# A graph network on one core: edge fields taken within the first selection, and sums that begin with the node values

## The diff under test

The loop over the rows goes. Row buffers become four (two of them in `AGG`), and each group's rows are loaded once: within the first selection, ScalarE takes the fields of group g+2, TensorE turns its parts, ScalarE writes them to DRAM, and SyncE loads them back. The shifts of a batch's block are no longer a table on all partitions: a table by batch is made once by a product with `chosen`, written to DRAM, and broadcast for each group. Targets are found on VectorE within the selection. In the two passes that sum by source, `AGG` begins as a copy of `H`, made by GpSimd, where it was cleared and `H` added later; the square of `dinv` is made once, so that one product with it takes the place of two.

```diff
@@ sync
-            def load_rows(i, s):
-                sp.dma_start(rows[s]..., rows_v[:, ds(i * RING + s * GB, GB), :]).then_inc(s_rows[s], 16)
+            def load_rows(g):
+                wait_past(sp, s_z, GB * (g - 3))
+                sp.dma_start(rows[g % 4].rearrange("p t k c -> p t (k c)"), rows_v[:, g * GB:(g + 1) * GB, :]).then_inc(s_rows[g % 4], 16)
+                wait_past(sp, s_found, g - 3)
+                sp.dma_start(shift[g % 4].rearrange("p a b -> p (a b)"), shift_dram[g * GB:(g + 1) * GB, :].rearrange("t b -> (t b)")
+                             .unsqueeze(0).to_broadcast([128, GB * NBX])).then_inc(s_rows[g % 4], 16)
...
-            rounds(sp, PAIRS, load_fields)
+            for g in range(2):
+                load_rows(g)
+            sp.wait_ge(s_value, 1)
+            load_rows(2)
...
                 if q == 0:
+                    for g in range(GROUPS):
+                        sp.wait_ge(s_gdram[g % 2], 16 * (g // 2 + 1))
+                        wait_past(sp, s_sel, GB * (g - 1))
+                        load_parts(g // 2, g % 2)
+                        if g + 3 < GROUPS:
+                            load_rows(g + 3)
@@ gpsimd
+                if q == 0:
+                    pool.memset(AGG, 0.0).then_inc(s_cleared, 1)
+                if d == SRC:
+                    pool.wait_ge(s_whole, q + 1)
+                    pool.tensor_copy(AGG, H).then_inc(s_cleared, 1)
+                pool.wait_ge(s_cleared, q + 1)
...
-                    pool.memset(AGG, 0.0).then_inc(s_cleared, 1)
+                    if PASSES[q + 1][0] == DST:
+                        pool.memset(AGG, 0.0).then_inc(s_cleared, 1)
@@ scalar
-            rounds(act, PAIRS, take_fields)
-            write_parts(SRC, 1)
             copy_parts(0, X)
+            act.wait_ge(s_const, 17)
+            take_fields(0)
+            take_fields(1)
+            write_group(0)
+            write_group(1)
...
-                    rounds(act, PAIRS, note_units)
+                    for t in range(BATCHES):
+                        g = t // GB + 2
+                        if t % GB == 0 and g < GROUPS:
+                            take_fields(g)
+                        if t % GB == 3 and g < GROUPS:
+                            write_group(g)
+                        add_degrees(t)
+                        note_unit(t)
@@ tensor
+            for k, (a, b) in enumerate(CHUNKS):
+                m = pe.matmul(bank[5][0:b - a, k * NB:(k + 1) * NB], chosen[:, a:b], run[:, :], start=True, stop=True)
...
+                        if kind == "edge" and t % GB == 1 and t // GB + 2 < GROUPS:
+                            turn_group(t // GB + 2)
@@ vector
+            def find_shifts(g):
+                cols = slice(g * GB, (g + 1) * GB)
+                dve.wait_ge(s_rows[g % 4], 32 * (g // 4 + 1))
+                for j in range(GB):
+                    v.scalar_tensor_tensor(shift[g % 4][:, j, :], lane[:, :], rows[g % 4][:, j, 0, D + 3:D + 4],
+                                           shift[g % 4][:, j, :], ALU.is_equal, ALU.mult).then_inc(s_hit, 1)
+                dve.wait_ge(s_hit, GB * (g + 1))
+                v.tensor_reduce(hit[:, g % 2, :], shift[g % 4], AX.X, ALU.add).then_inc(s_hit2, 1)
+                dve.wait_ge(s_hit2, g + 1)
+                v.tensor_tensor(goal[SRC][:, cols], hit[:, g % 2, :], meta_w[:, cols, META - 1], ALU.add).then_inc(s_found, 1)
...
+                elif kind == "edge":
+                    find_shifts(0)
+                    find_shifts(1)
+                    for t in range(BATCHES + 2):
+                        if t < BATCHES:
+                            if t % GB == 2 and t // GB + 2 < GROUPS:
+                                find_shifts(t // GB + 2)
+                            selector(t // RING, t % RING)
+                        if t >= 2:
+                            form((t - 2) // RING, (t - 2) % RING)
...
+                    step(v.tensor_tensor(stat[:, 3, :], dinv[:, :], dinv[:, :], ALU.mult))
...
-                    step(v.tensor_tensor(H, H, AGG, ALU.add))
+                    step(v.tensor_tensor(H3, A3, per_node(stat[:, 3, :] if q == 1 else dinv[:, :]), ALU.mult))
                     v.sem_inc(s_agg, 1)
-                    step(v.tensor_tensor(H3, H3, per_node(dinv[:, :]), ALU.mult))
-                    if q == 1:
-                        step(v.tensor_tensor(H3, H3, per_node(dinv[:, :]), ALU.mult))
-                    else:
+                    if q == 2:
```

More of the change, by code:

```diff
@@ L88, in gnn_program @@
         z_dram = nc.dram_tensor("whole_messages", (2 * U, ZROW), I32).ap()
-        shift_dram = nc.dram_tensor("cell_shift", (NB, NB), F32).ap()
+        shift_dram = nc.dram_tensor("shifts_by_batch", (BATCHES, NBX), F32).ap()
         block_dram = nc.dram_tensor("blocks_by_edge", (EC, 2, P), BF16).ap()
@@ L101, in gnn_program @@
         lane_r = sb("lane_r", [128, NBX * RC], U8)
-        lane = sb("lane", [128, NB])
+        lane = sb("lane", [128, NBX])
         here = sb("here", [128, 1])
@@ L140, in gnn_program @@
         begun = sb("begun", [NB, BATCHES])
+        chosen = sb("chosen", [NB, BATCHES])
+        stop = sb("stop", [NB, 1])
         dzero = sb("dzero", [NBX, NBX])
@@ L150, in gnn_program @@
         degree = sb("degree", [128, BATCHES])
[L153 to L159, removed]
+        hit = sb("hit", [128, 2, GB])
+        rows = [(AGG, TMP)[s // 2][:, s % 2 * GB * K * ROW:(s % 2 + 1) * GB * K * ROW].rearrange("p (t k c) -> p t k c", k=K, c=ROW)
+                for s in range(4)]
+        shift_rows = H[:, 2 * EC:2 * EC + 3 * NBX].rearrange("p (c b) -> p c b", b=NBX)
         WORK_N = 11400
@@ L203, in gnn_program @@
         used[0] = 0
-        hit = [carve(128, [GB, NB]) for _ in range(2)]
-        used[0] = 0
         part_u8 = WORK[:, 1024:1024 + -(-BATCHES * K // 128) * 32].bitcast(U8)
@@ L220, in gnn_program @@
         z_low = [carve(128, [K, D], BF16) for _ in range(GB)]
+        shift = [carve(128, [GB, NBX]) for _ in range(4)]
+        group_u8 = [carve(K * GB, [T], U8) for _ in range(2)]
         rest = [r.rearrange("p (k f) -> p k f", f=D) for r in rest_w]
@@ L256, in gnn_program @@
         s_tab, s_tabmm = sem("table_operand_ready"), sem("table_product_ready")
-        s_shift, s_shiftw, s_shiftb = sem("shifts_ready"), sem("shifts_written"), sem("shifts_on_all_lanes")
+        s_shift, s_shiftw = sem("shifts_ready"), sem("shifts_written")
         s_load = [sem(f"edge_rows_loaded{g}") for g in range(RB)]
@@ L263, in gnn_program @@
         s_scat = [sem(f"edges_scattered{g}") for g in range(RB)]
-        s_rows = [sem(f"rows_loaded{s}") for s in range(2)]
+        s_rows = [sem(f"rows_loaded{s}") for s in range(4)]
+        s_hit, s_hit2 = sem("shifts_compared"), sem("shifts_picked")
+        s_gturn, s_gcopy = sem("group_parts_turned"), sem("group_parts_copied")
+        s_gdram = [sem(f"group_parts_written{s}") for s in range(2)]
         s_took, s_found = sem("slot_fields_taken"), sem("unit_shifts_found")
         s_pturn, s_pcopy, s_pdram = sem("slot_parts_turned"), sem("turned_parts_copied"), sem("slot_parts_written")
-        s_target, s_noted, s_mcopied = sem("unit_targets_ready"), sem("unit_fields_added"), sem("unit_fields_taken")
+        s_noted, s_mcopied = sem("unit_fields_added"), sem("unit_fields_taken")
         s_value = sem("node_values_ready")
@@ L294, in gnn_program @@
         PAIRS = BATCHES // RING
+        GROUPS = BATCHES // GB
         QUADS = NB // QB
@@ L362, in _ @@
             sp.wait_ge(s_shift, 1)
-            sp.dma_start(shift_dram, run[:, :]).then_inc(s_shiftw, 16)
+            for k, (a, b) in enumerate(CHUNKS):
+                sp.dma_start(shift_dram[a:b, :], shift_rows[0:b - a, k, :]).then_inc(s_shiftw, 16)
             def load_columns(i, tail=False):
@@ L381, in _ @@
             load_columns(TURNS - 1, True)
-            sp.wait_ge(s_shiftw, 16)
-            sp.dma_start(shift, shift_dram.rearrange("a b -> (a b)").unsqueeze(0).to_broadcast([128, NB * NB])).then_inc(s_shiftb, 16)
-            def load_rows(i, s):
-                sp.dma_start(rows[s].rearrange("p t k c -> p t (k c)"),
-                             rows_v[:, ds(i * RING + s * GB, GB), :]).then_inc(s_rows[s], 16)
+            def load_rows(g):
[4 more added lines that the diff above has]
+                             .unsqueeze(0).to_broadcast([128, GB * NBX])).then_inc(s_rows[g % 4], 16)
             for g in range(RB):
                 sp.wait_ge(s_scat[g], TURNS * 16 * RC)
[L393 to L401, removed]
-            rounds(sp, PAIRS, load_fields)
+            sp.wait_ge(s_shiftw, 16 * len(CHUNKS))
+            for g in range(2):
+                load_rows(g)
+            sp.wait_ge(s_value, 1)
+            load_rows(2)
             for q, (d, kind) in enumerate(PASSES):
@@ L415, in load_more @@
                         load_parts(i + 1, s)
[L416 to L419, removed]
                 def load_messages(i):
@@ L431, in _ @@
```

(106 more changed lines are left out.)

## The program it belongs to

```python
# layer 0
m = relu(x[src] + edge_attr);  x = layernorm(x + (1 + eps) * x + segment_sum(m, dst))
# layer 1: loops are added, both directions of weight by degree
r, c = concat(src, loop), concat(dst, loop)
w = dinv[r] * dinv[c]                  # dinv = rsqrt(number of edges by source, with the loop)
y = x
for _ in range(2): y = segment_sum(w[:, None] * y[c], r)
x = layernorm(x + y)
# layer 2: two graph convolutions
h = relu(segment_sum(x[src], dst) @ w_rel1 + x @ w_root1 + b1)
x = layernorm(x + segment_sum(h[src], dst) @ w_rel2 + h @ w_root2 + b2)
# layer 3
x = layernorm(x + relu(segment_sum(edge_weight[:, None] * (x @ w)[src], dst) + b))
```

## Where the time went without the edit

| | |
|---|---|
| time of the profiled execution | 9043.21 us |
| its span | 9041.5 us |
| VectorE busy | 7098.8 us (79%) |
| TensorE busy, matmul | 6475.8 us (72%) |
| GpSimd busy | 5742.1 us (64%) |
| ScalarE busy | 4621.3 us (51%) |
| DMA moved | 2162.48 MB, mean 239 GB/s |

### Its profile

One profiled execution on the slowest core, in us unless ns is written; L12 is line 12 of the kernel. 1 busy time (PEld: TensorE's weight loads), 2 busy tenths in 40 slices (PEclk: granted clock), 3 DMA queues, 4 the chain that ended last, 5 costly groups with the idle time before them and its releaser, 6 DMA issues. The chain is left out here.

```text
span 9041.5 us, 224105 instructions
## 1 busy us (share of the span) xinstructions
PE 6475.8 (72%) x65909; PEld 5315.1 (59%) x65909; DVE 7098.8 (79%) x11423; ACT 4621.3 (51%) x13851; POOL 5742.1 (64%) x6132
## 2 busy tenths in 40 slices
PE   8877777777777037789956776685668667767777
PEld 8755555555555026689944555474557556656666
DVE  6655555555555467789999999899989889899996
ACT  0254545555444147754479319804960893189910
POOL 0388888888888126643357657765766576578863
PEclk9855555555555555555578997898889878955587
DMA  9566666766233789964469989997999799756695
GB/s 361 97 164 180 163 179 166 178 166 161 74 74 74 242 265 332 327 188 122 119 242 336 344 299 334 330 359 259 338 338 356 254 336 343 271 204 230 231 327 201
DMA packets 1139377, 2162.48 MB, mean 239 GB/s; under 512 B 391662, under 2 KB 607726, under 8 KB 1138510
## 3 DMA queue, kind: packets, MB, share of 16 engines
q1 hardware_dynamic: 812062, 1231.35, 45.1%
q0 software_dynamic: 224928, 663.45, 19.5%
q10 hardware_dynamic: 101904, 261.43, 9.0%
HBM read 1227.26 MB, written 928.49 MB: 238 GB/s over the span
## 5 line engine op out<-in xcount | busy, mean ns | idle before, releaser
L491 POOL DMA_INDIRECT edge_rows<-WORK x1664 | 2111.9, 1269 | 863.7 <-issue 493.3
L522 POOL DMA_INDIRECT messages_in_parts<-WORK,goal x1850 | 2000.2, 1081 | 720.9 <-issue 415.8
L1219 DVE TENSOR_TENSOR WORK<-WORK,psum 128x1024 bf16<-128x1024 uint8 x1480 | 1695.0, 1213 | 174.5 <-DMA WORK<-parts_by_slot 153.4
L541 POOL TENSOR_TENSOR BIG<-BIG,WORK 128x48 f32 x2220 | 1210.4, 545 | 978.2 <-ACT WORK L706 394.1
L690 ACT CAST WORK<-psum 128x432 bf16<-128x432 f32 (+1 forms) x4440 | 1736.9, 565 | 149.9 <-PE psum L923 141.8
L923 PE MATMUL psum<-BIG,WORK 128*128 x11840 | 1241.6, 265 | 760.8 <-DVE WORK L1219 698.2
L923 PEld LDWEIGHTS psum<-BIG,WORK 128*128 128x128 bf16 x11840 | 945.1, 115 | 1056.8 <-issue 1053.5
L1016 DVE TENSOR_TENSOR WORK<-lane_k,slot_part 128x1024 bf16<-128x1024 bf16 x2220 | 1548.3, 729 | 4.9 <-PE psum L923 4.9
L951 PE MATMUL psum<-WORK 128*128 128x144 bf16 x14800 | 1262.9, 236 | 330.0 <-DVE WORK L1016 269.4
L951 PEld LDWEIGHTS psum<-WORK 128*128 128x128 bf16 x14800 | 1101.7, 147 | 491.7 <-issue 382.4
L929 PE MATMUL psum<-BIG,WORK 128*128 x17760 | 940.3, 213 | 412.5 <-DVE WORK L1221 343.5
(11 more groups left out here) (180 smaller groups left out, 10126.5 us busy)
## 6 DMA issues: line engine op xcount, KB each, us to landing
WORK<-messages_in_parts SPq DMA_DIRECT2D x1850, 288.0 KB, 4.6
WORK<-parts_by_slot SPq DMA_DIRECT2D x444, 640.0 KB
BIG<-edge_rows SPq DMA_DIRECT2D x148, 1040.0 KB
messages_in_parts<-BIG ACTq DMA_DIRECT2D x37, 2880.0 KB
WORK<-blocks_by_edge SPq DMA_DIRECT2D x416, 256.0 KB
edge_rows<-BIG ACTq DMA_DIRECT2D x1, 76960.0 KB, 249.9
BIG<-whole_messages SPq DMA_DIRECT2D x370, 193.5 KB, 2.4
whole_messages<-BIG ACTq DMA_DIRECT2D x37, 1920.0 KB
```

What stands on the lines that cost most here:

```text
L491: pool.indirect_dma_start(rows_dram, bass.IndirectOffsetOnAxis(ap=at_stage[g][:, j:j + 1], axis=0), row_buf[g][:, j, :], None).then_inc(s_ ...
L522: pool.indirect_dma_start(unit_dram, bass.IndirectOffsetOnAxis(ap=goal[1 - d][:, t:t + 1], axis=0), msg[c].rearrange("p k f -> p (k f)"), ...
L541: pool.tensor_tensor(o, o, pair_sum[c // 2][:, c % 2, :], ALU.add).then_inc(s_added, 1)
L1219: m = v.tensor_tensor(SEL[c % GB], part_row[c // GB][:, c % GB, :], here_p.to_broadcast([128, T * K]), ALU.is_equal)
```

## Expected

It took the first selection to be bound by the DMA and SyncE's issue order, 11.1 us a group. Terms: -295 + 205 - 15 + 5 = -100 us, giving 8985 us, range 8860 to 9095 us.

## On the chip

Run time went up by 0.56%.

The changed kernel takes 9119.83 us, median of 29 runs, against 9070.82 us for the kernel before in as many: a ratio of 1.0056 (95% interval 1.0041 to 1.0071), slower by about half a per cent. Its profiled execution took 9106.13 us with a span of 9104.4 us, 62.9 us over the span before.

What follows compares the result with a forecast made beforehand.

Steps and rivals of the forecast that it cites:

- About 295 us leave the path with the loop over the rows: Before the first pass: reading all edge rows moves into the selection, leaving a prologue of 15 us; about 295 us saved.
- The moved work itself is not the limit: First selection: VectorE gains about 2.2 us a group on some 6.6 us, close to the DMA's pace, not above it.
- The issue order gives back about 205 us: First selection: SyncE's single queue makes a group 11.1 us, the selection 820 us against 614, giving back about 205 us.
- the way to the other side: First selection: full contention, 14 us a group, makes the selection 1036 us and the kernel 9200 us; chance of slower 0.11.
- Sums by source save 15 us: Two passes summing by source: whole-array operations of 5.06 us each go, two in the first, one in the second; 15 us.
- The extra table product costs about 5 us: The added product for the table of shifts: costs about 5 us.

## Afterwards

### Why the prediction was wrong

The forecast was 8985 us, 100 us below the median of the three runs then at hand; the kernel became slower, 9119.83 us for 9070.82. The main cause is the place of one load in a queue. In the first selection SyncE issues each group's parts, which the next selector needs at once, behind 1.3 MB of rows and shifts that are needed later. (A group is five batches; the parts are what VectorE makes a batch's one-hot selector from.) The selectors waited 387.6 us for parts, against 20.1 us before. With the parts put first, issued at nearly the same moment (a median of 0.7 us after the forming that releases them, for 1.1 us), and nothing else altered, that wait fell to 12.4 us, the selection from 958.9 to 776.8 us, and the kernel took 8941.58 us, a ratio of 0.9865 (0.9816 to 0.9915) to the kernel before.

The Trainium skill, "DMA: Bandwidth & Descriptors", section "Queues, rings and completion order", says that SyncE and ScalarE each own one row of rings, and that each DMA engine takes up descriptors in ring order. The trace agrees: parts issued 1.0 us after the rows were in use on VectorE only 10.25 us after the rows' issue, when 2.92 MB had moved.

Point by point, by the stages of the two profiled executions:

- **About 295 us leave the path with the loop over the rows: right.** The first selector runs at 3008.55 us, not 3301.83: 293 us earlier.
- **The moved work itself is not the limit: right.** Five comparisons of 314 ns, a reduction of 670 ns and an addition a group, 153.8 us in all, cost as forecast. VectorE's work in the selection grew by less, from 475.1 to 569.8 us, since the median selector took 744 ns where it had taken 935 ns; why is not shown. In the rest of the 958.9 us it is idle.
- **The issue order gives back about 205 us (8.5 us until the parts land plus 2.6 us until the next issue, 11.1 us a group): the mechanism was right, and this is the term that failed by its size.** A group took 12.96 us, 958.9 us over 74 groups against the 820 forecast: 345 us given back. Over the 70 rounds from one issue of rows to the next, the 2.6 us was 2.37 (median) and the 8.5 us was 10.85. At the 333 GB/s of the selection before, 8.5 us would move 2.83 MB, not far from a group's whole traffic, loads and stores, of some 2.9 MB. So what it left out is mainly time in which the DMA does not run at that rate: in the first 2 us after the issue it moved 0.24 MB (mean of the rounds), and from there until the parts were in use it ran at 308 GB/s. Then, while VectorE formed the messages that release the next issue, it all but stood, at 21 GB/s, for those 2.37 us. So the parts wait for everything that is in flight, and a slow start and the gap come on top. The forecast had named this as the way to the other side, at 14 us a group; 13 was enough.
- **Sums by source save 15 us: right.** From the first selector of the first pass by source to that of the next, 815.1 us became 804.7; for the second pass 837.1 became 833.1. That is 14.4 us. GpSimd's copies of `H` take 4.11 us each and start right after the issue of the selection's last store.
- **The extra table product costs about 5 us:** not resolved. The first load of rows is issued 2.8 us later (2987.39 for 2984.6); with only loads of the first selection reordered it came at 2999.72, so the stages before vary by more.

So -293 + 345 - 14 is +38 us of the 62.9 us between the two spans. The other 25 us lie in later stages, whose work is the same: the product after the fifth pass took 27.5 us longer and the last one 9.2 us less, each with another granted clock (below), and the fourth and fifth passes 7 us longer.

### What to carry to other kernels

When work moves into a stage, look at which load each engine waits for next, and put that load first in its queue: large loads with slack belong behind it. Where an issue waits for work that itself waits for the same queue, DMA and engines take turns; count a group as the whole traffic of its round, plus the DMA's start, plus the gap until the next issue, not as the larger of transfer and work. Here the same bytes and the same work took 958.9 or 776.8 us by the order of three issues.

### What was unexpected of the hardware

The product after the fifth pass (the same instructions in all four kernels) took two durations. Windows of the kernel before, and then of the changed one, from the last reduction to the first selector after it (columns as above):

```profile
7858.20:7930.70 72.50, 33.68 (x295) 33.45 (x294) 40.74 (x30) 36.78 (x63) 5.16 (x5) 0.73 0.00 1
```
```profile
7902.70:8002.70 100.00, 61.19 (x294) 60.15 (x294) 40.74 (x30) 36.73 (x63) 5.15 (x5) 0.52 0.00 1
```

The 294 matmuls took 33.7 us or 61.2 us of TensorE; within the product the granted clock was 0.85 on average in the first and 0.50, the lower of the two levels (1.2 and 2.4 GHz), in the second. Both followed a sum that had run at 1.00 for more than 150 us with TensorE busy some 81% of the time. Both kernels with the loads reordered took the long form too, 100.0 and 100.1 us, so these traces, one of each kernel, don't show whether the fifth product's clock changed by chance or with the change. In the product after the fourth pass there was no such line between old and new: 50.8 us before, 50.7 and 50.6 us in two of the changed kernels, and 78.1 us at a granted clock of 0.52 with the parts put first. In a stage that TensorE bounds, the clock is thus worth 27 us, beside the 49 us between the two medians; what decides it is open.
